# Windowed attention in front of a dense mixture of experts: the PV step of two heads issued as one duo

## The diff under test

The PV matmuls of two neighbouring pairs are issued together, on even steps, into one PSUM bank (columns 0 to 127 and 128 to 255), with one wait ahead of the four and one semaphore increment behind them. The two copies to aof stay two instructions and follow the four matmuls.

```diff
@@ -470,33 +470,39 @@
                inc=c_dve)
             vPTEV[d] = c_dve.v
 
-        def pemit_pv(pi):
-            w8, head = pi // H, pi % H
-            pvb = PV_banks[pi % 2]
-            pb = (head % 2) * HD
-            ic = head // 2
-
-            sp = pi % 2
-            d2 = pi // 2
-
-            def fpv1(e, pvb=pvb, head=head, d2=d2, sp=sp):
-                return e.matmul(pvb[0:HD, 0:P], vgt[0:GT, head * HD:(head + 1) * HD],
-                                sPT[0:GT, d2 % 2, sp * 256:sp * 256 + P],
-                                start=True, stop=False)
-            op("tensor", fpv1,
-               waits=[(c_dve, vPTEV[d2]), (c_act, v_v_act),
-                      (c_act, vAO.get(pi - 2, 0))], inc=None)
-
-            def fpv2(e, pvb=pvb, head=head, w8=w8, d2=d2, sp=sp):
-                return e.matmul(pvb[0:HD, 0:P], vt[:, w8, head * HD:(head + 1) * HD],
-                                sPT[:, d2 % 2, sp * 256 + P:sp * 256 + 256],
-                                start=False, stop=True)
-            op("tensor", fpv2, inc=c_pe)
-            vPV[pi] = c_pe.v
-            op("scalar", lambda e, pvb=pvb, pb=pb, ic=ic, w8=w8: e.copy(
-                aof[pb:pb + HD, ic, w8 * P:(w8 + 1) * P], pvb[0:HD, 0:P]),
-               waits=[(c_pe, vPV[pi])], inc=c_act)
-            vAO[pi] = c_act.v
+        def pemit_pv_duo(d):
+            w8, he = (2 * d) // H, (2 * d) % H
+            ic = he // 2
+            pvb = PV_banks[d % 2]
+            for sp in range(2):
+                pi = 2 * d + sp
+                head = he + sp
+
+                def fpv1(e, pvb=pvb, head=head, d=d, sp=sp):
+                    return e.matmul(pvb[0:HD, sp * P:(sp + 1) * P],
+                                    vgt[0:GT, head * HD:(head + 1) * HD],
+                                    sPT[0:GT, d % 2, sp * 256:sp * 256 + P],
+                                    start=True, stop=False)
+                op("tensor", fpv1,
+                   waits=[(c_dve, vPTEV[d]), (c_act, v_v_act),
+                          (c_act, vAO.get(2 * (d - 2) + 1, 0))]
+                   if sp == 0 else [], inc=None)
+
+                def fpv2(e, pvb=pvb, head=head, w8=w8, d=d, sp=sp):
+                    return e.matmul(pvb[0:HD, sp * P:(sp + 1) * P],
+                                    vt[:, w8, head * HD:(head + 1) * HD],
+                                    sPT[:, d % 2, sp * 256 + P:sp * 256 + 256],
+                                    start=False, stop=True)
+                op("tensor", fpv2, inc=(c_pe if sp == 1 else None))
+            vPV[2 * d] = vPV[2 * d + 1] = c_pe.v
+            for sp in range(2):
+                pi = 2 * d + sp
+                pb = ((he + sp) % 2) * HD
+                op("scalar", lambda e, pvb=pvb, pb=pb, ic=ic, w8=w8, sp=sp: e.copy(
+                    aof[pb:pb + HD, ic, w8 * P:(w8 + 1) * P],
+                    pvb[0:HD, sp * P:(sp + 1) * P]),
+                   waits=[(c_pe, vPV[2 * d])] if sp == 0 else [], inc=c_act)
+                vAO[pi] = c_act.v
 
         def pemit_oproj(t8):
             v_ao_w = vAO[t8 * H + H - 1]
@@ -538,8 +544,8 @@
             t8o = (j - 22) // 16
             if j >= 22 and (j - 22) % 16 == 0 and 0 <= t8o < 8:
                 pemit_oproj(t8o)
-            if 0 <= j - 6 < NPAIR:
-                pemit_pv(j - 6)
+            if j % 2 == 0 and 0 <= (j - 6) // 2 < NPAIR // 2:
+                pemit_pv_duo((j - 6) // 2)
             if j % 2 == 1 and 0 <= (j - 5) // 2 < NPAIR // 2:
                 pemit_tr_duo((j - 5) // 2)
             if 0 <= j - 3 < NPAIR:
```

## The computation

```python
s_g = jnp.einsum('bhnqd,bhgd->bhnqg', qw, kg) * scale      # 64 global keys
s_l = jnp.einsum('bhnqd,bhnkd->bhnqk', qw, kw) * scale     # the window's 128 keys
attn = jax.nn.softmax(jnp.concatenate([s_g, s_l], axis=-1), axis=-1)
out = (jnp.einsum('bhnqg,bhgd->bhnqd', attn[..., :g], vg)
       + jnp.einsum('bhnqk,bhnkd->bhnqd', attn[..., g:], vw))
return out @ Wo.T
```

## The kernel as it stood

| | before |
|---|---|
| times of three runs, us | 6630.3, 6984.38, 7821.87 |
| the profiled execution, us | 6630.3 |
| its span on the slowest core, us | 6628.5 |
| TensorE matmul busy | 6079.4 us (92%) |
| VectorE busy | 1843.8 us (28%) |
| ScalarE busy | 1075.2 us (16%) |
| mean granted TensorE clock | 0.939 |
| TensorE busy from 200 to 560 us of the span | 243.51 us, clock 0.59 |
| TensorE busy from 680 to 960 us | 166.20 us, clock 0.55 |

### Its profile

How to read it: one execution, slowest core, us unless ns; L and a number is a source line. 1 busy time by engine, 2 the same in 40 slices (tenths; PEclk the granted TensorE clock), 3 DMA queues, 4 the chain that set the end, 5 groups by cost and what they waited for, 6 DMA issues and landing times.

```text
span 6628.5 us, 76077 instructions; the slowest of 8 cores (6612.6 to 6628.5 us)
## 1 busy us (share of the span) xinstructions
PE 6079.4 (92%) x27766; PEld 2731.3 (41%) x28296; DVE 1843.8 (28%) x2972; ACT 1075.2 (16%) x2062; POOL 278.4 (4%) x530
## 2 busy tenths in 40 slices
PE   5667657999999999999999999999999999999999
PEld 2223234444444444444444444444444444444444
DVE  1331342222222222222222222222222222222222
ACT  3333332111111111111111111111111111111111
POOL 0000000000000000000000000000000000000000
PEclk9557558999999999999999999999999999999999
DMA  4002011222212222221222222222122212221212
GB/s 105 1 1 51 1 29 24 35 39 36 39 33 38 38 36 36 36 35 33 35 39 39 39 39 39 36 38 39 32 39 39 36 36 38 37 39 34 37 34 66
DMA packets 78922, 240.30 MB, mean 36 GB/s; under 512 B 9330, under 2 KB 9346, under 8 KB 77026
## 3 DMA queue, kind: packets, MB, share of 16 engines
q0 software_dynamic: 75312, 218.33, 19.0%
q1 hardware_dynamic: 2962, 12.88, 0.5%
q10 hardware_dynamic: 288, 4.19, 0.2%
HBM read 445.29 MB, written 8.39 MB: 68 GB/s over the span
## 4 chain that ended last, share of the span: by engine, by line
PE 89%; ACT 4%; issue 3%; DVE 3%; DMA 1%; ACTq 0%; DVEq 0%; another core or an unknown queue 0%; POOL 0%; POOLq 0%
PE pE L843 14%; PE pA L788 13%; PE pF L843 13%; PE pB L788 13%; PE pD L788 13%; PE pC L788 13%; ACT P_sb L436 2%; PE pF L515 2%; ACT aof L496 1%; PE pE L320 1%; PE pF L320 1%; DVE x_sb L855 1%; PE pE L830 1%; PE pF L830 1%; PE pC L483 0%
## 5 line engine op out<-in xcount | busy, mean ns | idle before, releaser
L843 PE MATMUL pE<-w2rg,act_sb 128*128 128x512 bf16 x4004 | 989.5, 388 | 70.6 <-DVE act_sb L806 43.5
L788 PE MATMUL pA<-xn2f,w1rg 128*128 128x512 bf16 x4022 | 964.1, 380 | 39.2 <-DVE x_sb L855 31.6
L843 PE MATMUL pF<-w2rg,act_sb 128*128 128x512 bf16 x4018 | 966.4, 381 | 4.8 <-issue 0.6
L788 PE MATMUL pD<-xn2f,w1rg 128*128 128x512 bf16 x4010 | 959.7, 379 | 4.6
L788 PE MATMUL pB<-xn2f,w1rg 128*128 128x512 bf16 x4013 | 959.6, 379 | 4.0
L788 PE MATMUL pC<-xn2f,w1rg 128*128 128x512 bf16 x4012 | 958.2, 379 | 4.3
L799 ACT ACTIVATE a1st<-pB,b1c 128x512 bf16<-128x512 f32 x512 | 351.8, 687 | 3398.2 <-PE pB L788 3318.0
L806 DVE SCALAR_TENSOR_TENSOR act_sb<-pA,b1c,a1st 128x512 bf16<-128x512 f32 x512 | 384.4, 751 | 1445.1 <-ACT a1st L799 1445.1
L806 DVE SCALAR_TENSOR_TENSOR act_sb<-pC,b1c,a1st 128x512 bf16<-128x512 f32 x512 | 384.4, 751 | 1391.3 <-ACT a1st L799 1391.3
L843 PEld LDWEIGHTS pE<-w2rg,act_sb 128*128 128x128 bf16 x4096 | 394.5, 99 | 570.8 <-issue 136.2
L788 PEld LDWEIGHTS pA<-xn2f,w1rg 128*128 128x128 bf16 x4096 | 398.8, 98 | 525.6 <-issue 50.7
(11 more groups left out here) (174 smaller groups left out, 1830.2 us busy)
## 6 DMA issues: line engine op xcount, KB each, us to landing
w1rg<-w1r POOLq DMA_DIRECT2D x256, 512.0 KB, 5.3
w2rg<-w POOLq DMA_DIRECT2D x256, 256.0 KB, 7.9
out<-x_sb SPq DMA_DIRECT2D x16, 512.0 KB
x_sb<-x ACTq DMA_DIRECT2D x2, 2048.0 KB, 14.5
x_sb<-x SPq DMA_DIRECT2D x2, 2048.0 KB, 26.3
wsl<-wqt POOLq DMA_DIRECT2D x2, 2048.0 KB, 16.8
wsl<-wkt POOLq DMA_DIRECT2D x2, 2048.0 KB, 27.9
wsl<-wvt POOLq DMA_DIRECT2D x2, 2048.0 KB, 13.8
```

Of the source, the lines that this page charges most:

```text
L788: return e.matmul(ps[:], w1rg[:, slot, dc, hx, :], xn2f[:, dc, th * 512:(th + 1) * 512], start=(dc == 0), stop=(dc == DC - 1))
L843: return e.matmul(ps[:], act_sb[:, fsl, tt * P:(tt + 1) * P], w2rg[:, slot, dh * 512:(dh + 1) * 512], start=first, stop=fin)
```

## A guess before measuring

One serial loop, with neither TensorE nor ScalarE full, was taken to pace the attention. 112 duos at 0.87 us more gave +97 us on 6630 us, with projection duos and FFN adding nothing: 6727 us, range 6685 to 6758.

## Timing with the edit

The edit cost 1.5% of the run time.

| | before | after |
|---|---|---|
| the profiled execution, us | 6630.3 | 6702.24 |
| spans of its 8 cores, us | 6612.6 to 6628.5, mean 6619.6 | 6691.3 to 6700.4, mean 6697.8 |
| TensorE matmul busy, us | 6079.4 (92%) | 6101.5 (91%) |
| one duo in the steady loop, us | 3.92 | 4.75 |
| first expert matmul starts at, us, mean of 8 cores | 1040.4 | 1120.8 |

The ratio of after to before is 1.0149, with a 95% interval of 1.0107 to 1.0191: slower by 1.5%, clear of the noise and within 2%. The kernel ran 13 times with a median of 7550.23 us, outside the forecast's range: in most of these executions, as in many of the kernel before, the cores of one die or of both showed a lower granted clock and took longer, and the ratio leaves these executions out. For the changed kernel the ratio rests on 6702.24 and 6749.62 us.

The account below looks back on a forecast made before the run.

Parts of the forecast that it names:

- The loop of 3.92 us and its growth by 0.87 us: Attention: one serial loop just closes at 3.92 us; two matmuls and one copy step add 0.87 us a duo.
- No gain from fewer waits, from back-to-back exponentials or from the S matmuls behind the transposes: Attention: back-to-back exponentials and S matmuls behind transposes were off the chain already; only some waits go, no work.
- The duos with an output projection hide the move and pay nothing: One duo of eight: TensorE reaches the projection some 0.4 us earlier, covering the second copy's 0.35 us.
- TensorE is at its lower clock here already, so more idling costs no clock.: Attention: TensorE already runs at its lower clock, so added idling was put at 0 us.
- The total: Whole kernel: 112 duos at 0.87 us, +97 us on 6630 us, 6727 us, 1.5% slower; within 2%: 0.84.
- The strongest way to the other side: Attention: projection duos pay too, copies wait on each other; 128 x 1.1 = 141 us, 6771 us; over 2% slower: 0.13.

## Looking back

### Why the prediction was right on the loop and wrong on the clock

The main cause of the +78 us is the order: more work was put behind a wait that paces all engines. The attention is paced by one serial loop: exponential, scaling, transposes, the copy of the transposes to sPT, PV, copies of the PV result to aof, next exponential. The change put a second PV pair (0.49 us) and a second copy (0.34 us) into it. A duo, which is two neighbouring pairs of window and head, went from 3.92 to 4.75 us, 92.9 us over the 112 duos without an output projection. With the changed order but a bank and a signal for each pair, the duo took 4.41 us; with one copy of a duo moved behind the exponential, 4.40 us; with both moved, 3.07 us, and that kernel was faster than the one before (ratio 0.9834). So the order alone is 0.49 of the 0.83 us. The common bank and the single signal did not keep that last kernel from being the fastest, so they cost nothing where the copies stand off the loop. In the changed order they hold the first copy back until the second PV pair is done, and that is the other 0.34 us.

- *The loop of 3.92 us and its growth by 0.87 us.* The loop was right, and the growth close: 0.83 us. The PV matmuls were taken at about 0.26 us each and came to 0.49 us for the two, the copy at 0.35 us and came to 0.34 us. Over 112 duos that is 92.9 us where 97 us were forecast.
- *No gain from fewer waits, from back-to-back exponentials or from the S matmuls behind the transposes.* Right: these do not lie on this chain, and TensorE even has a new stop of 0.33 us in each duo, for the scaled P_sb, where the moved PV pair used to be.
- *The duos with an output projection hide the move and pay nothing.* Close, where the projection itself kept its pace. With a bank and a signal for each pair, a projection matmul took 596 ns on average and 590 ns before; there a duo with a projection took 13.30 us against 13.13 us before, 0.17 us more, where the others took 0.49 us more. That this comes from TensorE reaching the projection 0.4 us earlier was argued, and no run shows it.
- *"TensorE is at its lower clock here already, so more idling costs no clock."* This is the step that failed: the clock's part was put at 0 us, and the duos with a projection, where it acts, came out 17.5 us shorter. The loop did stay at 0.50, but the projection did not. The clock rose inside it more often: the second of its two groups of eight matmuls was done in under 2.1 us in 87 of 128 projections after the change and in 35 of 128 before, and the mean matmul took 521 instead of 590 ns. From its first to its last matmul a projection took 6.59 instead of 7.51 us, 14.7 us over 16. The PV matmuls right behind it could share the higher clock, with starts 0.17 us apart instead of about 0.24 us on core 1. In all, the 14 duos with a projection took 166.22 us instead of 183.75 us. With the loop's 92.9 us, 5.1 us more outside the duos, which was not counted, and 2.3 us less in the experts, that gives the 78.2 us of the spans.
- *The total.* Forecast were 6727 us, 1.5% slower, and most likely a change within 2%. The direction and the class held. The profiled run is 6702.24 us, 25 us below the forecast. Of these, 19 us are the terms above (97 - 78.2). The other 6 us come from the start at 6630 us, a time of the slowest core 10 us above the mean span of 6619.6 us, while after the change the time stands 4 us above the mean. The range of 6685 to 6758 us had no term for the spread of single executions, which the three times of the kernel before (6630.3 to 7821.87 us) already showed, and the median of 7550.23 us lies outside it.
- *The strongest way to the other side: 1.1 us a duo because the two copies wait on each other, and all duos pay, 6771 us.* It did not come: the two copies follow each other at 0.34 us (411.39 to 411.73 us in the trace after) and do not wait on each other further.

Within one kernel the projection's clock can be seen at work too. On the cores of the kernel before whose projection matmuls took 575 to 584 ns the experts began at 1035.3 to 1037.6 us, on those with 601 to 603 ns at 1043.8 to 1044.7 us.

What stays open is why the clock rose more often in the projections after the change. It is not the length of the loop alone: at 3.92 us a duo the projection matmul took 590 ns, at 4.41 us with a bank and a signal for each pair 596 ns, at 4.40 us with one copy moved 561 ns, at 4.75 us 521 ns, at 3.07 us 543 ns. No run isolates it. The Trainium skill's page "TensorE: Matmul & The Clock Gate", Part 1, section "What's actually happening", says that where the clock rises is variable from run to run of one kernel. The trace agrees in kind: cores of one execution of one program differed, 575 against 603 ns.

### What to carry to other kernels

In a software pipeline over in-order engines, write down the loop that closes on itself, with the measured duration of each piece, before grouping work: the same two matmuls cost nothing in a gap and 0.49 us behind the wait that everyone shares. What follows them in an engine's order counts as much: the copies cost 0.69 us ahead of the exponential, and moving them behind it returned 1.68 us a duo. Fewer waits and semaphores were worth nothing by themselves here. A burst of matmuls inside such a loop had no fixed price either, since the clock could be at either of its two levels: the mean projection matmul took from 521 to 596 ns over five kernels.

### What the runs showed that was not expected

TensorE's granted clock rose from 0.50 to 1.00 within an output projection of the changed kernel, between its two groups of eight matmuls (3.19 and then 1.89 us). In the duo just ahead of it the engine had been busy for 2.58 of 4.76 us at clock 0.50. In a projection of the kernel before it stayed at 0.50, though the engine had been busy for 8.03 of the 12.70 us ahead of it. So the loop with more idle time was followed by the faster projection. Two kernels with nearly the same loop (4.41 us with a bank and a signal for each pair, 4.40 us with one copy moved) differed by 35 ns in the mean projection matmul and by 13.3 us in the sum of their 14 duos with a projection (186.17 and 172.83 us, the second on cores 4 to 7).

In the kernel with both copies moved, the pace passed to VectorE: transposes, sPT copy and two scalings close the loop at 3.07 us, though VectorE was busy for only 1.29 of these 3.07 us.
